# First level of a block-triangular inversion: two heads per VectorE operation, and the transposed copy made by TensorE and ScalarE in place of GpSimd

## The chip, the core and the metric

The kernel runs on one core of one Trainium2 chip. The metric is the device time of one execution in microseconds (us). TensorE (PE in the rows), VectorE (DVE), ScalarE (ACT), GpSimd (POOL) and SyncE (SP) each run their own instruction list and meet through semaphores, which the kernel sets and waits on by hand: `then_inc(sem(...), n)` adds n when an instruction is done, `wait_ge(sem(...), n)` holds an engine until the semaphore has reached n.

## The reference

The program is two layers of a small transformer over 8 sequences of 64 tokens with 256 features, all in 32-bit floats: cross-attention, a "short memory", and a sum over eight experts in the first layer, then cross-attention, self-attention and a routed expert layer in the second. The change lies in the short memory alone. With 64 tokens per sequence there is a single chunk, so the running state is zero and what is left of the reference for each of 4 heads is:

```
A0    = -where(strict, einsum('bnid,bnjd->bnij', wk, wk) * L, 0)
A     = inv(eye - A0)
intra =  where(strict, einsum('bnid,bnjd->bnij', rk, wk) * L, 0)
v_new = A @ v
o     = intra @ v_new
out   = out + (alpha * o) @ Wr.T
```

`eye - A0` is a 64x64 lower-triangular matrix with ones on its diagonal, one for each of the 32 pairs of sequence and head. Inverting these 32 matrices is the work around the change.

## The kernel before

The eight sequences lie in four tiles of 128 tokens (`NT` = 4), two sequences in a tile: one in partitions 0 to 63, one in partitions 64 to 127 (`halves`). So for each head h (`MH` = 4) the eight 64x64 matrices of a head fill an array of 128 partitions by 4 x 64 = 256 columns, and T, TT, MT, X, IT and the masks' products `CT[k]` are all such arrays, four heads each. `PS` is PSUM with its 8 banks; bank h holds the Gram matrix wk.wk of head h, bank 4 + h that of rk and wk. SBUF arrays of this stage are all cut out of one large tensor, so the trace calls each of them "arena".

The inverse is built by doubling: T holds the inverse of the diagonal blocks of size 2, 4, 8, ..., and TT its transpose. One level k takes, for each head, X = (CT[k]' T) in bank h, copied to SBUF by ScalarE (`b_x` releases it, `b_xsb` says it is done), then a product of X with TT in bank h and one with TT and X in bank 4 + h (`b_tx`), which VectorE subtracts from TT and T. There are five levels, k = 1 to 5 (`LEVELS` = 6). In a level TensorE first goes through the four heads with the first product and then through the four heads with the other two (on the last level with one). `product` (L901 to L907) issues eight 64x64 matmuls, each recorded as two instructions, so that one product of one head is 16 records on line L905.

Before the first level VectorE makes, head by head (L1737 to L1742): T = Gram x `low0g`, MT = Gram x `decayed`, then T = pick64 - T (`pick64` is the 64x64 identity in both halves), which releases `b_t`, and `CT[1]` = MT x mask `up1`, which releases `b_ct`. GpSimd waits for `b_t` of a head and makes TT of it in two operations (L643 and L645): MT x mask `up0`, then pick64 minus that; both raise `b_pool`. After the four heads GpSimd makes `CT[2]` to `CT[5]` (L648, 16 operations) and multiplies the four IT arrays by `decayed` (L652); IT is what ScalarE copied from banks 4 to 7 (L1392, `b_copied`). TensorE needs TT and the empty bank 4 + h only for the second products of level 1. TensorE, VectorE and ScalarE run the instructions in the order in which the code writes them. Behind the five levels come the products with v (L931) and with IT (L942), the output projection, a residual with its normalisation, and then the expert layer.

## Time and profile before

| | |
|---|---|
| Median of 3 runs | 892.08 us (889.93 to 894.46) |
| Time of the profiled execution | 891.09 us |
| Its span in the profile | 889.3 us |
| Mean granted TensorE clock of the span | 0.988 |
| TensorE, VectorE, ScalarE busy | 838.4, 517.6, 421.5 us |
| GpSimd busy | 103.8 us |
| Gram matrices to the start of the last product of level 1's first pass | 292.61 to 300.78 us |
| Five levels up to the products with v | to 327.86 us |

The span runs from the first to the last recorded instruction; the time of the execution has 1.8 us more around it. All times in rows are counted from the start of the span. "Granted clock" is the share of full speed that TensorE's clock was given: 1.00 is 2.4 GHz, 0.50 is 1.2 GHz, and a value between is a mean over a stretch that holds some of both.

### The profile page before, as it was taken

The numbers are of one execution on the slowest core, as the hardware profiler recorded it, in microseconds if no ns is written. First come the engines' busy times: TensorE is split into PE (matmuls) and PEld (weight loads), VectorE is DVE, ScalarE is ACT, GpSimd is POOL, SyncE is SP. The second block draws the span as 40 slices with busy tenths as digits, with TensorE's granted clock in tenths as the row PEclk, the third lists the DMA queues.
The fourth block names the chain that finished last, engine by engine and source line by source line (L and its number), as shares of the span: only waits on it lengthen the run. The fifth ranks groups of instructions, "written<-read, shape, count | busy, mean of one in ns | idle before, by whom it ended". The sixth has DMA issues, their size and how long they took to land.

```text
span 889.3 us, 20146 instructions
## 1 busy us (share of the span) xinstructions
PE 838.4 (94%) x7924; PEld 680.0 (76%) x7924; DVE 517.6 (58%) x1218; ACT 421.5 (47%) x853; POOL 103.8 (12%) x102
## 2 busy tenths in 40 slices
PE   7999999999889798999999999999989999879997
PEld 5888888888647796888888888885379957668785
DVE  6777887877537657555555555554356533675332
ACT  4666657667641224445455444443456542522221
POOL 1323331240000610000000000000011000400100
PEclk9999999999999899999999999999999999899999
DMA  8445664475180000303303303007326668033950
GB/s 319 173 144 197 232 217 168 161 261 179 48 355 1 3 4 0 140 3 141 143 0 141 141 8 134 0 0 248 130 93 240 247 252 341 13 131 117 377 235 25
DMA packets 26012, 128.15 MB, mean 144 GB/s; under 512 B 2376, under 2 KB 8416, under 8 KB 21856
## 3 DMA queue, kind: packets, MB, share of 16 engines
q1 hardware_dynamic: 24624, 110.87, 33.4%
q0 software_dynamic: 1328, 16.41, 4.7%
q8 instruction: 46, 0.75, 0.3%
q14 instruction: 14, 0.11, 0.0%
HBM read 126.75 MB, written 0.52 MB: 143 GB/s over the span
## 4 chain that ended last, share of the span: by engine, by line
PE 83%; DVE 9%; DMA 3%; ACT 2%; issue 2%; SPq 1%; DVEq 0%; ACTq 0%
PE PS L460 13%; PE PS L462 13%; PE PS L461 13%; PE PS L784 6%; PE PS L1229 3%; PE PS L905 3%; PE PS L796 3%; PE PS L773 3%; PE PS L1030 3%; PE PS L1241 3%; PE PS L1049 3%; PE PS L480 2%; PE PS L1018 2%; PE PS L1003 2%; DMA arena<-in_bias 2%
## 5 line engine op out<-in xcount | busy, mean ns | idle before, releaser
L1411 ACT CAST w_h<-arena 128x768 fp32r<-128x768 f32 x64 | 53.4, 835 | 124.8 <-PE PS L462 124.8
L1768 DVE TENSOR_TENSOR w_l<-arena,w_h 128x768 fp32r<-128x768 f32 x64 | 61.2, 957 | 86.7 <-ACT w_h L1411 86.6
L460 PE MATMUL PS<-xnT_h,w_h 128*128 128x512 f32 x256 | 99.7, 389 | 1.4 <-DVE xnT_l L454 1.4
L461 PE MATMUL PS<-xnT_l,w_h 128*128 128x512 f32 x256 | 99.6, 389 | 0.0
L462 PE MATMUL PS<-xnT_h,w_l 128*128 128x512 f32 x256 | 99.6, 389 | 0.0
L1613 DVE CUSTOM_DVE_ANT_0 arena<-PS,arena 128x512 f32<-128x512 f32 x128 | 86.8, 715 | 19.2 <-PE PS L773 18.0
L1309 ACT ACTIVATE arena<-arena 128x1024 f32<-128x1024 f32 x64 | 73.5, 1150 | 10.2 <-DVE arena L1613 10.1
L784 PE MATMUL PS<-consts,arena 128*128 128x128 f32 x512 | 68.3, 277 | 0.7 <-ACT arena L1314 0.4
L784 PEld LDWEIGHTS PS<-consts,arena 128*128 128x128 f32 x512 | 55.9, 141 | 10.6 <-issue 3.6
L1775 DVE TENSOR_TENSOR arena<-PS,arena 128x512 f32<-128x512 f32 x64 | 44.3, 692 | 29.4 <-PE PS L462 27.7
L460 PEld LDWEIGHTS PS<-xnT_h,w_h 128*128 128x128 f32 x256 | 48.0, 188 | 11.8 <-DVE xnT_l L454 1.8
L461 PEld LDWEIGHTS PS<-xnT_l,w_h 128*128 128x128 f32 x256 | 48.1, 188 | 9.9
L462 PEld LDWEIGHTS PS<-xnT_h,w_l 128*128 128x128 f32 x256 | 48.0, 188 | 9.9
L1620 DVE COPY arena<-PS 128x512 f32<-128x512 f32 x64 | 44.0, 688 | 16.9 <-PE PS L784 15.0
L460 PE MATMUL PS<-h_h,w_h 128*128 128x512 f32 x128 | 49.8, 389 | 0.0
L461 PE MATMUL PS<-h_l,w_h 128*128 128x512 f32 x128 | 49.8, 389 | 0.0
L462 PE MATMUL PS<-h_h,w_l 128*128 128x512 f32 x128 | 49.8, 389 | 0.0
L1314 ACT COPY arena<-PS 128x512 f32<-128x512 f32 x64 | 37.2, 584 | 24.8 <-PE PS L784 24.8
L661 POOL COPY tmp_tok<-arena 128x1024 f32 (+1 forms) x4 | 4.2, 1041 | 354.0 <-ACT arena L1451 334.0
L1780 DVE TENSOR_TENSOR h_l<-arena,h_h 128x512 fp32r<-128x512 f32 x64 | 43.8, 684 | 1.4 <-ACT h_h L1421 1.4
L1421 ACT CAST h_h<-arena 128x512 fp32r<-128x512 f32 x64 | 39.5, 617 | 4.8 <-DVE arena L1775 4.8
L1416 ACT ACTIVATE arena<-PS 128x512 f32<-128x512 f32 x64 | 38.3, 598 | 3.3 <-PE PS L462 3.1
(316 smaller groups left out, 1783.9 us busy)
## 6 DMA issues: line engine op xcount, KB each, us to landing
arena<-in_bias SPq DMA_DIRECT2D x64, 512.0 KB, 4.3
arena<-in_wall SPq DMA_DIRECT2D x8, 3072.0 KB, 10.0
arena<-in_wf SPq DMA_DIRECT2D x8, 2052.0 KB, 11.6
hT<-in_ctxT SPq DMA_DIRECT2D x12, 1024.0 KB, 6.0
arena<-in_ctxT SPq DMA_DIRECT2D x4, 1024.0 KB, 7.0
arena<-in_ctxG SPq DMA_DIRECT2D x4, 1024.0 KB, 5.1
hT<-in_ctxG SPq DMA_DIRECT2D x4, 1024.0 KB, 4.9
arena<-in_w SPq DMA_DIRECT2D x2, 1024.0 KB, 6.1
```

What stands on the lines that cost most here:

```text
L460: pe.matmul(out, a[0], b[0], start=start, stop=False)
L461: pe.matmul(out, a[0], b[1], start=False, stop=False)
L462: return pe.matmul(out, a[1], b[0], start=False, stop=stop)
L784: last = pe.transpose(PS[:, n, c * P:(c + 1) * P], ring[:, u, (4 * g + c) * P:(4 * g + c + 1) * P], C("ident"))
L1309: act.activation(ring[:, u, :], ring[:, u, :], ACT.Exp, bias=nmax0[:, 1, u:u + 1], scale=-1.0, accum_out=rsum0[:, u:u + 1]).then_inc(sem(" ...
L1411: act.copy(w_h[:, s % 4, :], stage[s // 8 % 2][:, s % 8, :]).then_inc(sem("c_wh"), 1)
L1421: act.copy(h_h[:, s % 4, :], hm[:, s % 2, :]).then_inc(sem("c_hh"), 1)
L1613: dve.tensor_tensor_reduce(out=ring[:, u, c], in0=bank(j), in1=ring[:, u, c], scale=-1.0, scalar=nmax0[:, 0, u:u + 1] if half else 3e38, o ...
L1620: dve.tensor_copy(pT[:, u % 4, 0:4, :].rearrange("p a b -> p (a b)"), bank(tile_bank("T", u, 0)))\
L1768: dve.tensor_tensor(w_l[:, s % 4, :], stage[s // 8 % 2][:, s % 8, :], wide(w_h[:, s % 4, :]), ALU.subtract).then_inc(sem("c_wl"), 1)
L1775: dve.tensor_tensor(hm[:, s % 2, :], bank(2 + s % 2), sg[:, s % 2, :], ALU.mult)\
L1780: dve.tensor_tensor(h_l[:, s % 4, :], hm[:, s % 2, :], wide(h_h[:, s % 4, :]), ALU.subtract)\
```

## The change

VectorE's loop over four heads becomes one over two pairs of heads: each of its four operations now covers the 512 columns of two heads, reads two PSUM banks at once where it reads the Gram matrices, and raises its semaphore by 2. GpSimd no longer makes TT; it starts its masks `CT[2]` to `CT[5]` once all four heads of `CT[1]` are there. TT comes from TensorE instead: eight more matmuls per head with T as the stationary operand and `pick64` as the moving one put T's transpose in bank 4 + h, as soon as `b_t` has come and ScalarE has taken the old contents out of that bank; ScalarE then copies it to TT. The second products of level 1 wait for that copy (`b_copied` 7 + h) in place of GpSimd's.

```diff
--- before.py
+++ after.py
@@ -638,11 +638,7 @@
             def masked(name):
                 return bcast(C(name), 1, (NT, S))
 
-            for h in range(MH):
-                pool.wait_ge(sem("b_t"), h + 1)
-                pool.tensor_tensor(TT[:, h], MT[:, h], masked("up0"), ALU.mult).then_inc(sem("b_pool"), 1)
-                pool.wait_ge(sem("b_pool"), 2 * h + 1)
-                pool.tensor_tensor(TT[:, h], masked("pick64"), TT[:, h], ALU.subtract).then_inc(sem("b_pool"), 1)
+            pool.wait_ge(sem("b_ct"), MH)
             for k in range(2, LEVELS):
                 for h in range(MH):
                     pool.tensor_tensor(CT[k][:, h], MT[:, h], masked(f"up{k}"), ALU.mult)\
@@ -910,15 +906,20 @@
                 for h in range(MH):
                     pe.wait_ge(sem("b_t"), 4 * (k - 1) + h + 1)
                     if k == 1:
+                        pe.wait_ge(sem("b_copied"), 3 + h)
+                        for t in range(NT):
+                            for r in halves:
+                                last = pe.matmul(PS[r, 4 + h, t * S:(t + 1) * S], T[r, h, t, :], C("pick64")[r],
+                                                 start=True, stop=True)
+                        last.then_inc(sem("b_x"), 1)
                         pe.wait_ge(sem("b_ct"), h + 1)
                     else:
-                        pe.wait_ge(sem("b_pool"), 2 * MH + MH * (k - 2) + h + 1)
+                        pe.wait_ge(sem("b_pool"), MH * (k - 2) + h + 1)
                     product(0, h, CT[k], T).then_inc(sem("b_x"), 1)
                 for h in range(MH):
                     pe.wait_ge(sem("b_xsb"), 4 * (k - 1) + h + 1)
                     if k == 1:
-                        pe.wait_ge(sem("b_pool"), 2 * h + 2)
-                        pe.wait_ge(sem("b_copied"), 3 + h)
+                        pe.wait_ge(sem("b_copied"), 7 + h)
                     last = product(0, h, X, TT)
                     if k < LEVELS - 1:
                         last = product(4, h, TT, X)
@@ -932,7 +933,7 @@
                                          start=True, stop=True)
                     if h == MH - 1 and t % 2:
                         last.then_inc(sem("b_vn"), 1)
-            pe.wait_ge(sem("b_pool"), 2 * MH + MH * (LEVELS - 2) + MH)
+            pe.wait_ge(sem("b_pool"), MH * (LEVELS - 2) + MH)
             for t in range(NT):
                 if t % 2 == 0:
                     pe.wait_ge(sem("b_vnsb"), t // 2 + 1)
@@ -1393,7 +1394,11 @@
                    .then_inc(sem("b_copied"), 1)
             for k in range(1, LEVELS):
                 for h in range(MH):
-                    act.wait_ge(sem("b_x"), 4 * (k - 1) + h + 1)
+                    if k == 1:
+                        act.wait_ge(sem("b_x"), 2 * h + 1)
+                        act.copy(TT[:, h].rearrange("p a b -> p (a b)"), PS[:, 4 + h, 0:NT * S])\
+                           .then_inc(sem("b_copied"), 1)
+                    act.wait_ge(sem("b_x"), 4 * k + h + 1 if k > 1 else 2 * h + 2)
                     act.copy(X[:, h].rearrange("p a b -> p (a b)"), PS[:, h, 0:NT * S]).then_inc(sem("b_xsb"), 1)
             for i in range(2):
                 act.wait_ge(sem("b_vn"), i + 1)
@@ -1734,12 +1739,17 @@
                .then_inc(sem("tr_sb"), 1)
             tiles = lambda ap: bcast(ap, 1, (NT, S))
             blocks = lambda b: PS[:, b, 0:NT * S].rearrange("p (t c) -> p t c", t=NT)
-            for h in range(MH):
-                dve.wait_ge(sem("b_gram"), 4 * (h // 2) + 1 + h % 2)
-                ch.add(dve.tensor_tensor(T[:, h], blocks(h), tiles(low0g[:, h, :]), ALU.mult))
-                ch.step(dve.tensor_tensor(MT[:, h], blocks(h), tiles(decayed[:, h, :]), ALU.mult))
-                dve.tensor_tensor(T[:, h], tiles(C("pick64")), T[:, h], ALU.subtract).then_inc(sem("b_t"), 1)
-                dve.tensor_tensor(CT[1][:, h], MT[:, h], tiles(C("up1")), ALU.mult).then_inc(sem("b_ct"), 1)
+            for hp in range(MH // 2):
+                two_heads = slice(2 * hp, 2 * hp + 2)
+                grams = PS[:, two_heads, 0:NT * S].rearrange("p h (t c) -> p h t c", t=NT)
+                per_head = lambda ap: bcast(ap[:, two_heads, :], 2, (2, NT, S))
+                per_tile = lambda ap: ap[:, two_heads].rearrange("p h t c -> p (h t) c")
+                mask = lambda name: bcast(C(name), 1, (2 * NT, S))
+                dve.wait_ge(sem("b_gram"), 4 * hp + 2)
+                ch.add(dve.tensor_tensor(T[:, two_heads], grams, per_head(low0g), ALU.mult))
+                ch.step(dve.tensor_tensor(MT[:, two_heads], grams, per_head(decayed), ALU.mult))
+                dve.tensor_tensor(per_tile(T), mask("pick64"), per_tile(T), ALU.subtract).then_inc(sem("b_t"), 2)
+                dve.tensor_tensor(per_tile(CT[1]), per_tile(MT), mask("up1"), ALU.mult).then_inc(sem("b_ct"), 2)
             for k in range(1, LEVELS):
                 for h in range(MH):
                     dve.wait_ge(sem("b_tx"), 4 * (k - 1) + h + 1)
```

How the instructions stand on an engine is shown below by the built program's order (names as in the trace; "waits" are the semaphores that an instruction waits for; x7 is seven more like it). VectorE, the four operations of one head and the first of the next head, before:

```order
L1739 TENSOR_TENSOR arena<-PS,arena 128x256 [waits b_gram]
L1740 TENSOR_TENSOR arena<-PS,arena 128x256
L1741 TENSOR_TENSOR arena<-consts,arena 128x256 [waits dve_own]
L1742 TENSOR_TENSOR arena<-arena,consts 128x256
L1739 TENSOR_TENSOR arena<-PS,arena 128x256 [waits b_gram]
```

and now, for the second pair of heads, where L1749 to L1752 are the same four operations over 512 columns, and L1756 is the update of TT in level 1:

```order
L1749 TENSOR_TENSOR arena<-PS,arena 128x512 [waits b_gram]
L1750 TENSOR_TENSOR arena<-PS,arena 128x512
L1751 TENSOR_TENSOR arena<-consts,arena 128x512 [waits dve_own]
L1752 TENSOR_TENSOR arena<-arena,consts 128x512
L1756 TENSOR_TENSOR arena<-arena,PS 128x256 [waits b_tx]
```

The four operations come twice now, and came four times before; VectorE hands over two heads at a time.

TensorE, the first products of the last two heads in level 1 and the second products of head 0, before (L905 is `product`):

```order
L905 MATMUL PS<-arena 64x64 [waits b_ct,b_t]
L905 MATMUL PS<-arena 64x64 x7
L905 MATMUL PS<-arena 64x64 [waits b_ct,b_t]
L905 MATMUL PS<-arena 64x64 x7
L905 MATMUL PS<-arena 64x64 [waits b_copied,b_pool,b_xsb]
L905 MATMUL PS<-arena 64x64 x15
```

and now, from the end of head 2 on (L901 is `product`, L912 the new products with the identity):

```order
L901 MATMUL PS<-arena 64x64 x7
L912 MATMUL PS<-consts,arena 64x64 [waits b_copied,b_t]
L912 MATMUL PS<-consts,arena 64x64 x7
L901 MATMUL PS<-arena 64x64 [waits b_ct]
L901 MATMUL PS<-arena 64x64 x7
L901 MATMUL PS<-arena 64x64 [waits b_copied,b_xsb]
L901 MATMUL PS<-arena 64x64 x15
```

A group of eight matmuls has moved in ahead of each first product, and the wait for `b_t` has gone to it; in the second products the wait for GpSimd (`b_pool`) is gone.

On ScalarE a copy to TT (L1399 of the new program) stands ahead of each of the first four copies to X (L1402); before, the four copies to IT were followed at once by the copies to X.

## Rows read from the trace of the kernel before

**Rows 1.** The page: the chain that ended last, by engine.

```profile
PE 83%; DVE 9%; DMA 3%; ACT 2%; issue 2%; SPq 1%; DVEq 0%; ACTq 0%
```

**Rows 2.** Chain in order of time, 285 to 345: start us, us, what.

```profile
300.30 0.35 DVE arena L1742
300.78 27.07 PE PS L905 x848
327.86 1.65 PE PS L931 x56
329.53 0.59 ACT arena L1400
```

**Rows 3.** Timeline of the first level; idle before an instruction in brackets.

```profile
293.34 0.42 DVE L1739 TENSOR_TENSOR arena<-PS,arena 128x256 f32<-128x256 f32 x1 [0.78 <-PE PS L896]
293.68 0.41 DVE L1740 TENSOR_TENSOR arena<-PS,arena 128x256 f32<-128x256 f32 x1
...
294.13 0.42 DVE L1741 TENSOR_TENSOR arena<-consts,arena 128x256 f32<-128x256 f32 x1
294.47 0.41 DVE L1742 TENSOR_TENSOR arena<-arena,consts 128x256 f32<-128x256 f32 x1
294.72 0.67 POOL L643 TENSOR_TENSOR arena<-arena,consts 128x256 f32<-128x256 f32 x1 [104.66 <-DVE arena L1741]
...
294.81 0.41 DVE L1739 TENSOR_TENSOR arena<-PS,arena 128x256 f32<-128x256 f32 x1
...
295.03 0.68 PE L905 MATMUL PS<-arena 64*64 64x64 f32 x16 [0.33 <-DVE arena L1742]
...
295.46 0.72 POOL L645 TENSOR_TENSOR arena<-consts,arena 128x256 f32<-128x256 f32 x1
295.59 0.88 DVE L1741 TENSOR_TENSOR arena<-consts,arena 128x256 f32<-128x256 f32 x1
295.75 0.37 ACT L1397 COPY arena<-PS 128x256 f32<-128x256 f32 x1 [0.37 <-PE PS L905]
...
298.86 1.12 PE L905 MATMUL PS<-arena 64*64 64x64 f32 x16 [1.18 <-DVE arena L1742]
...
299.42 0.89 DVE L1741 TENSOR_TENSOR arena<-consts,arena 128x256 f32<-128x256 f32 x1
```

**Rows 4.** Stretches: us, busy (x instructions) by engine, granted clock.

```profile
291.00:292.00 1.00, 0.35 (x4) 0.11 (x2) 0.72 (x2) 0.61 (x2) 0.00 (x0) 1.00 0.00 0
...
298.50:299.00 0.50, 0.14 (x3) 0.17 (x4) 0.50 (x3) 0.00 (x0) 0.50 (x1) 0.69 0.00 0
301.00:302.00 1.00, 1.00 (x23) 1.00 (x23) 0.00 (x0) 0.06 (x1) 0.92 (x3) 0.50 0.08 16
...
305.50:306.00 0.50, 0.50 (x23) 0.50 (x21) 0.50 (x2) 0.00 (x0) 0.50 (x2) 0.98 0.12 33
306.00:307.00 1.00, 1.00 (x42) 1.00 (x40) 0.67 (x3) 0.00 (x0) 1.00 (x3) 1.00 0.00 0
...
769.00:770.00 1.00, 0.00 (x0) 0.00 (x0) 0.97 (x2) 0.23 (x1) 0.00 (x0) 0.86 0.00 0
770.00:771.00 1.00, 0.32 (x2) 0.35 (x3) 1.00 (x2) 0.43 (x1) 0.00 (x0) 0.50 0.00 0
776.00:777.00 1.00, 1.00 (x34) 0.83 (x36) 0.00 (x0) 1.00 (x3) 0.00 (x0) 0.72 0.00 0
```

**Rows 5.** Timeline of the later levels: DVE, ACT, POOL and PE.

```profile
301.90 9.55 POOL L648 TENSOR_TENSOR arena<-arena,consts 128x256 f32<-128x256 f32 x16
...
315.76 0.42 DVE L1746 TENSOR_TENSOR arena<-arena,PS 128x256 f32<-128x256 f32 x1 [2.05 <-PE PS L905]
...
321.36 0.42 DVE L1746 TENSOR_TENSOR arena<-arena,PS 128x256 f32<-128x256 f32 x1 [2.05 <-PE PS L905]
...
327.62 1.97 PEld L931 LDWEIGHTS PS<-arena 64*64 64x64 f32 x64
```

**Rows 6.** The page, costliest groups: an operation of 512 columns.

```profile
L1775 DVE TENSOR_TENSOR arena<-PS,arena 128x512 f32<-128x512 f32 x64 | 44.3, 692 | 29.4 <-PE PS L462 27.7
```

## The prediction

> **What bounds the kernel now.** I read the chain that ended last first: TensorE holds 83% of the span and VectorE 9% [rows 1]. Then I followed the same chain in order of time around the change [rows 2]. Up to 300.65 us it runs over VectorE's sixteen operations, the first of which starts at 293.34 [rows 3], and from 300.78 over TensorE's line L905 without a gap to the products with v at 327.86; behind them it goes on over ScalarE and TensorE in turn, with nothing in it that waits for a transfer. So whatever ends the first level's preparation earlier, or lets L905 run faster, moves the rest of the program forward.
>
> The timeline then shows what the 7.3 us of VectorE are [rows 3]. In head 0 an operation of 256 columns takes 0.42 us, the next one starts 0.34 us after it where it needs no result, and 0.45 us after it where it does (293.68 to 294.13): 0.34 + 0.45 + 0.34 + 0.34 = 1.47 us a head. In the other three heads L1741 takes 0.88 or 0.89 us instead. GpSimd's L645 runs from 295.46 to 296.18, and L1741, started at 295.59, ends at 296.47: it lasts until 0.29 us after GpSimd's end, as if it had been held until then. Both read two arrays of SBUF, while L1739, which reads PSUM, takes 0.41 us beside L643 (294.81). So GpSimd costs 3 x 0.46 = 1.4 us here, and 4 x 1.47 + 1.4 = 7.3 us is the whole.
>
> The stretches by granted clock show a second loss [rows 4]. TensorE gets 1.00 until some moment after 298.5 and 0.50 from there; from the 0.69 of the half microsecond the fall is at 298.69, and from the 0.98 of 305.50 to 306.00 the rise is at 305.52. Before the fall it worked in pieces of 0.7 us once in 1.9 us [rows 3]. In these 6.8 us at 1.2 GHz the same 16 records take 1.12 us where they took 0.68 [rows 3], and a microsecond holds 23 records where later it holds 42 (those that overlap its edges are counted, so the ratio is not exactly 2) [rows 4].
>
> How fast L905 can go is read from its steady levels: VectorE's first update of a level starts at 315.76 and again at 321.36 [rows 5]. A level has 4 x 24 matmuls, 192 records, so 5.60 us / 192 = 29.2 ns a record, 0.47 us a product of a head at 2.4 GHz and 0.93 us at 1.2 GHz.
>
> **The change part by part.**
>
> *VectorE.* An operation of 512 columns takes 0.69 us where one operand is in PSUM [rows 6]; the next independent one I let start 0.08 us before its end, as for 256 columns, so after 0.61 us, and one that needs the result 0.04 us after its end. The pair waits for the Gram matrix of its second head, four records later than now, 0.06 us: first operation at 293.40, the second at 294.01, its end at 294.70, the third 294.74 to 295.43 (b_t, heads 0 and 1), the fourth 295.35 to 296.04 (b_ct). The second pair starts at 295.96 and gives b_t at 297.99 and b_ct at 298.60. With GpSimd idle the third operation is not held. CT[1] of head 3 is thus there at 298.60 and not at 300.65: 2.05 us earlier, of which 1.4 are GpSimd's and the rest the start of eight operations fewer. No row has a four-part pattern over two banks or two SBUF operands of 512 columns. Bounds: 0.84 us duration and 0.68 us spacing if doubling the columns doubles everything, which puts the end 0.6 us later; and from below the cost of the columns alone, 2 x (0.69 - 0.42) = 0.54 us for each of the eight, which puts it 0.8 us earlier. I take 0.69, since columns and engine are the same.
>
> *TensorE.* The new products are 4 x 16 records, 4 x 0.47 = 1.9 us at full clock. They use the same pair of 64x64 corners as L905, so its 29.2 ns holds; the nearest other price, 128 records of the Gram matrices in 2.09 us, is for four corners at once and would make them half as dear, 0.9 us less in all. From VectorE's end to TensorE's first matmul it is 0.15 us (294.88 to 295.03) [rows 3]. So: transposes of head 0 at 295.58 to 296.05, its product at 296.19 to 296.66, head 1 to 297.59, then idle; transposes of head 2 at 298.14 to 298.61, its product 298.75 to 299.22, transposes of head 3 to 299.69, its product to 300.15. Only one group of transposes and one product more than now stand behind the last hand-over, since those of heads 0 and 1 fall where TensorE was idle. Now the second products of level 1 start at 300.78 + 16 records at half clock, 301.71. They start at 300.15: **1.6 us** gained.
>
> *The clock.* TensorE now works 2 x 0.93 us in the 2.0 us from 295.58 on and, after 0.5 us of idleness, without a pause, where before it worked 0.7 us in every 1.9. I take it that the clock then stays at 1.00. Before, L905's second products run at half clock from 301.71 to 305.52, 3.8 us, which is work of 1.9 us: **1.9 us** gained. Nothing tells this from a row directly; the nearest is that the clock was 1.00 still at 291 to 292 us, where TensorE was busy 0.35 of the microsecond [rows 4], so that short gaps alone don't bring it down.
>
> *ScalarE* gets four copies of 0.37 us more. TT of head 3 is in PSUM at about 299.9, copied by 300.3, X of head 3 by 300.8; TensorE wants them when it comes to head 3, 3 x 0.93 us after 300.15, at 302.9. Hidden with 2 us to spare; with that cover gone a copy would cost 0.37 us. The copies to IT that must have emptied banks 4 to 7 run while VectorE makes the first pair.
>
> *GpSimd* loses its eight operations and starts its sixteen masks at about 298.7 rather than 301.90. They take 9.55 us [rows 5], 0.6 us each: CT[2] of head 0 is ready at 299.3, and level 2 asks for it at 300.15 + 4 x 0.93 = 303.9. Behind them nothing waits before the products with IT. The masks no longer meet an operation of VectorE with two SBUF operands, since the updates in the levels read PSUM.
>
> Sum: 1.6 + 1.9 = 3.5 us off the end of the levels, the products with v then start at 324.1 and not 327.62 [rows 5]. Nothing behind is fixed in time there, so all of it reaches the end: 891.09 - 3.5 = 887.6 us for the profiled execution, whose time is 1.0 us under the median; by the median 892.08 - 3.5 = **888.6 us**. That is 0.4%, and about 0.5% is what a measurement of this kernel can tell from no change.
>
> **The rivals.**
>
> *The clock falls all the same, where it falls now.* Then everything TensorE does from 298.69 to 305.52 takes twice its time; it would be issuing nearly without a pause there, so 3.4 us are lost and the gain is 3.5 - 3.4 = 0.1 us: 892.0 us. For it: between 294.7 and 295.6, and 297.8 and 298.1, TensorE is still idle, and half of its new work is of a kind whose effect on the clock no row shows alone. Against it: its busy share before 298.7 rises from a third to over two thirds. The Trainium skill has a rule that speaks for it: "TensorE: Matmul & The Clock Gate", section "Part 4: PE-mode transpose", says that a transposition in TensorE's transpose mode does not count as work for the clock in the same way as a product. By it the new groups would be as good as idle, the activity before the fall would be that of the kernel before, and the time would be 892.0 us; but the page speaks of the transpose mode, and here the groups are plain matmuls with an identity operand. No run yet shows whether it holds. 0.18.
>
> *The clock falls earlier, and it is slower.* VectorE now gives nothing to TensorE before 295.43, where head 0 came at 294.88; the idle time behind the Gram matrices grows from 0.4 to 0.9 us. If the clock fell there, at 295.6, and came back only at 305.5 as now, TensorE's 9.9 us from 295.6 would hold 170 records of the 960 to do, and the other 790 would end 23.1 us later, at 328.6 against 327.6: 1.0 us slower, 893.1 us. It decides from a rise later than about 303.5, for each microsecond at half clock costs 0.5. Against it: the longer and emptier gap before the Gram matrices left the clock at 1.00 [rows 4]. 0.05.
>
> *The gain comes, and a loss or a gain elsewhere hides or doubles it.* A second fall of the clock lies at 769.7, in an idle stretch of TensorE that ends at 770.7, and lasts to 776.6 [rows 4]: 5.9 us of work at half clock, worth 2.9 us. If shifting the program by 3.5 us lets it fall for less time, up to 2.9 us more are gained, 885.7 us; if for longer, or if a new one appears, some 2 us are lost, 890.6 us. 0.12.
>
> *The change doesn't do what it says:* the wide operations cost as much as two, and the products with the identity come late. With the bound above the gain is 3.5 - 0.6 = 2.9 us, which is inside the forecast. It is no case of its own.
>
> **How the numbers follow.** The forecast (clock stays) has 0.65, with 887.0 to 890.0 us as its own range: the bounds of VectorE's operations make the gain 2.9 to 4.3 us, and three runs spread over 4.5 us, so that a median moves by nearly 1 us of itself. The rivals have 0.18, 0.05 and 0.12. The range takes in the clock's rival with most of that spread, and the half of the last rival that lies nearer: 886.6 to 892.8 us. Faster by over 0.5% means under 887.6 us: a quarter of the forecast by measurement spread, and half of the last rival, together 0.22. Slower by over 0.5%, above 896.5 us, is reached by none of the cases alone, and 0.05 stands for what I did not see. The rest, 0.73, is within 0.5%.
>
> **What would show it.** Right: the third wide operation of the second pair at 0.7 us and not above; the last of VectorE's eight ending near 298.6; the second products of level 1 from 300.2; granted clock 1.00 from 295 to 306; products with v at 324.1. Wrong: a granted clock of 0.50 anywhere from 295 to 306 takes back 0.5 us for each microsecond; wide operations of 0.85 us or more; a wait of TensorE for ScalarE's copies in level 1, or for CT[2].

## The result and the profile after

The changed kernel takes 890.44 us (median of 22 runs, 886.05 to 894.42), the kernel before 893.18 us (22 runs, 888.70 to 897.79). The ratio is 0.997 with a 95% interval of 0.9955 to 0.9984: faster by 2.7 us, somewhere between 1.4 and 4.0. The forecast was 888.6 us, 3.5 us less than before.

Single runs of either kernel differ by 8 to 9 us, and part of that lies ahead of the change: the Gram matrices begin at 292.61 us in the profile of before and at 295.08 in that of after. So I read the stage from a start of its own, VectorE's first operation on a Gram matrix, to the first matmul with v. Called "the stage" below, it took 34.3 us before (293.34 to 327.68) and 31.1 us after.

The chain in order of time after the change, to be held against [rows 2]:

```profile
296.31 0.69 DVE arena L1749
...
300.30 0.70 DVE arena L1751
301.05 0.68 PE PS L912 x16
301.73 0.60 PE PS L901 x16
...
302.80 24.73 PE PS L901 x848
327.53 1.66 PE PS L932 x56
```

VectorE's part of the chain now runs from 296.31 to 300.99, and behind it the chain goes to TensorE: transposes of head 2, its product, transposes of head 3, and then the uninterrupted run of L901 (the product of head 3 and all that follows).

The timeline of the same kernel, which answers to [rows 3] and [rows 5]:

```profile
295.08 3.64 PE L892 MATMUL PS<-arena 64*64 64x64 f32 x128 [1.26 <-DVE arena L1738]
...
297.70 0.69 DVE L1751 TENSOR_TENSOR arena<-consts,arena 128x512 f32<-128x512 f32 x1
...
298.55 0.64 PE L912 MATMUL PS<-consts,arena 64*64 64x64 f32 x16
...
299.30 0.39 ACT L1399 COPY arena<-PS 128x256 f32<-128x256 f32 x1
...
301.76 9.54 POOL L644 TENSOR_TENSOR arena<-arena,consts 128x256 f32<-128x256 f32 x16 [109.60 <-DVE arena L1752]
...
302.17 0.63 PE L912 MATMUL PS<-consts,arena 64*64 64x64 f32 x16
...
302.63 24.90 PE L901 MATMUL PS<-arena 64*64 64x64 f32 x848
...
315.45 0.42 DVE L1756 TENSOR_TENSOR arena<-arena,PS 128x256 f32<-128x256 f32 x1 [2.05 <-PE PS L901]
...
321.05 0.42 DVE L1756 TENSOR_TENSOR arena<-arena,PS 128x256 f32<-128x256 f32 x1 [2.05 <-PE PS L901]
```

What the reader is to see: the wide operations take 0.69 us in both pairs, so L1751 is no longer stretched as L1741 was. TensorE's 16 new records take 0.64 us, and ScalarE copies them at 299.30. GpSimd starts at 301.76 and is not waited for. The product of head 3 starts at 302.17 + 0.47, so the second products start at 303.10, 6.79 us after VectorE's first operation. Before, they start at 301.66, with the 17th record of the run of L905 that begins at 300.78 [rows 2], and that is 301.66 - 293.34 = 8.32 us (the prediction worked out 301.71). A level still takes 5.60 us (315.45 to 321.05).

The stretches of after by granted clock, for [rows 4]:

```profile
294.00:295.00 1.00, 0.00 (x0) 0.00 (x0) 1.00 (x2) 0.92 (x2) 0.00 (x0) 1.00 0.00 0
295.00:296.00 1.00, 0.92 (x34) 0.92 (x37) 0.03 (x1) 0.00 (x0) 0.00 (x0) 0.56 0.00 0
298.00:299.00 1.00, 1.00 (x48) 1.00 (x40) 1.00 (x3) 0.24 (x1) 0.00 (x0) 0.73 0.00 0
...
305.00:306.00 1.00, 1.00 (x42) 1.00 (x38) 0.75 (x2) 0.00 (x0) 1.00 (x3) 1.00 0.00 0
```

The clock is back at 1.00 before 299 and stays there through the levels, as at 305. It did fall, but earlier: at 295.12, just after the Gram matrices had begun and behind a microsecond in which VectorE and ScalarE worked and TensorE did nothing (294 to 295). The change does not reach back to that place, and TensorE's pause of 1.26 us stands there in before too, without a fall. Of the twelve profiles whose instructions are the same up to there, four have the fall (after, wide_only, identity_twice, fill_transp_again), and what decides it stays open. The fall made the Gram matrices take 3.64 us where they took 2.1, and VectorE start 1.23 us after their start and not 0.73. It was over at 298.54, as TensorE's first group of the first level began (298.55).

### The profile page after: what moved, and what is told of

Read it like the earlier page. It is cut to its first block, busy times and chain, and to the rows that moved or that the text cites. A ratio compares the mean times of both kernels' runs of the same rounds, so it can differ in the third digit from the quotient of the medians.

```text
span 887.1 us, 20264 instructions
## 1 busy us (share of the span) xinstructions
PE 838.5 (95%) x7988; PEld 680.3 (77%) x7988; DVE 516.2 (58%) x1210; ACT 423.0 (48%) x857; POOL 98.1 (11%) x94
## 4 chain that ended last, share of the span: by engine, by line
PE 82%; DVE 8%; DMA 3%; issue 3%; ACT 2%; SPq 1%; DVEq 0%; ACTq 0%
PE PS L460 13%; PE PS L462 13%; PE PS L461 13%; PE PS L780 5%; PE PS L1230 3%; PE PS L1031 3%; PE PS L1050 3%; PE PS L901 3%; PE PS L1242 3%; PE PS L792 3%; PE PS L769 3%; DMA arena<-in_bias 3%; PE PS L480 2%; PE PS L1019 2%; PE PS L1004 2%
## 6 DMA issues: line engine op xcount, KB each, us to landing
arena<-in_wall SPq DMA_DIRECT2D x8, 3072.0 KB, 10.1
```

## The experiments

All were compared with the kernel before on the same chip, in 12 runs each where a ratio is given (after in 22). The interval of a ratio from 12 runs is some 4 us wide, so that most verdicts come from the profile of the stage, counted from VectorE's first operation (us):

| kernel | last VectorE operation ends | second products of level 1 start | stage | ratio to before |
|---|---|---|---|---|
| before | 7.30 | 8.32 | 34.34 | |
| before_again | 7.29 | 8.32 | 34.39 | |
| after | 5.29 | 6.79 | 31.06 | 0.997 (0.9955 to 0.9984) |
| after_again | 5.29 | 6.79 | 31.05 | |
| wide_only | 6.27 | 8.15 | 33.01 | 0.9998 (0.9975 to 1.0021) |
| tensor_tt_only | 5.94 | 6.63 | 32.15 | 0.9968 (0.9945 to 0.999) |
| gpsimd_later | 5.93 | 7.62 | 34.08 | 1.0003 (0.9984 to 1.0022) |
| pair_then_singles | 5.61 | 6.31 | 31.12 | 0.997 (0.9945 to 0.9994) |
| fill_matmul | 7.30 | 7.93 | 33.83 | 0.9986 (0.9961 to 1.0011) |
| fill_transpose | 7.33 | 7.96 | 32.39 | 0.9976 (0.9951 to 1.0001) |
| fill_transp_again | 7.31 | 8.07 | 32.34 | |
| after_filled | 5.29 | 6.84 | 32.31 | 0.9963 (0.9938 to 0.9987) |
| identity_twice | 5.28 | 7.98 | 32.43 | 0.9965 (0.9942 to 0.9988) |
| pair_singles_filled | 5.61 | 7.09 | 31.40 | 0.9977 (0.9952 to 1.0002) |

The second products start with the 17th record after head 3's first one, read record by record: 0.47 to 0.52 us behind it at full clock, 0.86 to 0.88 at half. In gpsimd_later they have a start of their own (301.65). How long a stretch at half clock really takes is seen from VectorE's updates of TT in level 1, between which TensorE does the two second products of a head, 32 records. Before:

```profile
303.64 0.42 DVE L1746 TENSOR_TENSOR arena<-arena,PS 128x256 f32<-128x256 f32 x1 [3.01 <-PE PS L905]
...
305.35 0.42 DVE L1746 TENSOR_TENSOR arena<-arena,PS 128x256 f32<-128x256 f32 x1 [0.95 <-PE PS L905]
```

and after:

```profile
304.25 0.42 DVE L1756 TENSOR_TENSOR arena<-arena,PS 128x256 f32<-128x256 f32 x1 [2.65 <-PE PS L901]
...
305.18 0.42 DVE L1756 TENSOR_TENSOR arena<-arena,PS 128x256 f32<-128x256 f32 x1 [0.18 <-PE PS L901]
```

That is 1.71 us at a granted clock of 0.50 against 0.93 us at 1.00, or 53 ns a record against 29: half the clock made these products 1.83 times as long, not twice.

**before_again and after_again**: the two kernels once more.

> The kernel before once more, for a second profile. If the fall of the clock in the first level follows from TensorE's pauses there, it is at 0.50 again for some us between 297 and 308 us, and the second products of level 1 start at 7.9 us or later after VectorE's first operation. If the first profile caught an accident, 1.00 throughout, products with v at 32.2 us and not 34.3 after it, and the clock's part of the predicted gain (1.9 us) isn't there in most runs.

The timeline of before_again, and its stretches by clock:

```profile
299.40 0.43 DVE L1739 TENSOR_TENSOR arena<-PS,arena 128x256 f32<-128x256 f32 x1 [0.79 <-PE PS L896]
...
301.65 0.88 DVE L1741 TENSOR_TENSOR arena<-consts,arena 128x256 f32<-128x256 f32 x1
...
304.89 0.96 PEld L905 LDWEIGHTS PS<-arena 64*64 64x64 f32 x16 [1.30 <-DVE arena L1741]
```

```profile
304.00:305.00 1.00, 0.07 (x2) 0.10 (x4) 1.00 (x3) 0.14 (x1) 0.64 (x2) 0.93 0.00 0
...
311.00:312.00 1.00, 1.00 (x30) 1.00 (x28) 0.59 (x2) 0.00 (x0) 1.00 (x2) 0.66 0.06 16
```

Though the program had reached this point 6 us later, the stage has the same length within 0.05 us, L1741 the same 0.88 us, and the clock falls again in the first level, between the second and the third product, at 304.86, and comes back at 311.68, 12.3 us after VectorE's first operation (305.52 - 293.34 = 12.2 in the first profile). It is no accident of one profile.

> The changed kernel once more. My theory: granted clock 1.00 from VectorE's first wide operation to the products with v, whatever happens before it; a fall at the Gram matrices, as in the first profile, comes or not by the moment. Second products of level 1 at 6.8 us; products with v at 31.1 us, or up to 1.3 us later with pauses in the supply of instructions as in tensor_tt_only. Rival: a fall within the first level, as before.

The timeline of after_again:

```profile
294.80 1.96 PEld L892 LDWEIGHTS PS<-arena 64*64 64x64 f32 x128 [1.50 <-DVE arena L1738]
...
295.59 0.69 DVE L1749 TENSOR_TENSOR arena<-PS,arena 128x512 f32<-128x512 f32 x1 [0.84 <-PE PS L892]
...
301.86 24.82 PEld L901 LDWEIGHTS PS<-arena 64*64 64x64 f32 x848
...
326.59 1.54 PEld L932 LDWEIGHTS PS<-arena 64*64 64x64 f32 x50
```

The stage is 31.05 us long, and here the Gram matrices had full clock as well (128 weight loads in 1.96 us, VectorE's start 0.79 us after theirs). So the stage's gain of 3.3 us is there in both pairs of profiles; what comes ahead of it varies.

**wide_only**: the pairs of heads without the other part. The kernel before with this loop on VectorE:

```diff
+            for hp in range(MH // 2):
+                two_heads = slice(2 * hp, 2 * hp + 2)
...
-            for h in range(MH):
-                dve.wait_ge(sem("b_gram"), 4 * (h // 2) + 1 + h % 2)
```

> One part alone: VectorE's pairs of heads, with GpSimd still making TT. Times from VectorE's first operation on the Gram matrices (before: second products of level 1 start at 8.4 us, after: 6.8 us). My theory, that GpSimd's two-operand work holds VectorE: GpSimd now starts after the pair's third operation, meets operations of the second pair and holds one or two of them by 0.3 to 0.7 us each; second products at about 7.0 us at full clock, VectorE's last operation at 5.5 to 6.0 us. TensorE still pauses for over 2 us between the pairs, so some of the stage should be at half clock. Rival (the wide operations bring nothing, only the smaller load on GpSimd does): second products at 8 us or later.

The timeline of wide_only at the second pair, and its clock:

```profile
298.42 0.63 POOL L643 TENSOR_TENSOR arena<-arena,consts 128x256 f32<-128x256 f32 x1
298.46 1.14 DVE L1746 TENSOR_TENSOR arena<-consts,arena 128x512 f32<-128x512 f32 x1
299.13 1.05 POOL L645 TENSOR_TENSOR arena<-consts,arena 128x256 f32<-128x256 f32 x1
299.52 1.21 DVE L1747 TENSOR_TENSOR arena<-arena,consts 128x512 f32<-128x512 f32 x1
...
300.88 4.84 PE L905 MATMUL PS<-arena 64*64 64x64 f32 x112 [2.43 <-DVE arena L1747]
```

```profile
300.00:301.00 1.00, 0.12 (x2) 0.15 (x4) 0.73 (x1) 0.00 (x0) 1.00 (x2) 0.75 0.00 0
301.00:302.00 1.00, 1.00 (x21) 1.00 (x23) 0.00 (x0) 0.00 (x0) 0.92 (x3) 0.50 0.00 0
```

GpSimd's L643 starts at 298.42, 0.04 us ahead of VectorE's L1746, which then lasts 1.14 us instead of 0.69; L1747, beside L645, lasts 1.21 us. Each of the two ends 0.55 us after GpSimd's operation beside it (299.60 against 299.05, 300.73 against 300.18), and the second pair ends 1.0 us later than in after. TensorE had nothing to do from 298.45 to 300.88 (idle for 2.43 us), the clock fell at 300.5, and both products of the pair ran at half speed. So the hold and the clock came as in my theory, but its times did not: VectorE's last operation ended at 6.27 us, not by 6.0, and the second products started at 8.15 us and not at 7.0, where the rival had put them (8 or later). Of the 1.15 us, 0.8 are the two products at half clock, 0.87 us each against 0.47, and the rest is VectorE's.

The stage is 1.3 us shorter than before's, yet its second products start only 0.17 us sooner. The rest is the clock, which was at 0.50 for 3.4 us in the first level here (300.49 to 303.90) and for 6.8 us in both profiles of before. That the shorter fall belongs to the pairs is not shown by one profile, and the time of the program shows no gain at all.

**tensor_tt_only**: TT from TensorE and ScalarE, with VectorE's loop as it was. The changed kernel with:

```diff
-            for hp in range(MH // 2):
...
+            for h in range(MH):
+                dve.wait_ge(sem("b_gram"), 4 * (h // 2) + 1 + h % 2)
```

> The other part alone: VectorE goes head by head as before, TT comes from TensorE and ScalarE. No GpSimd beside VectorE, so a head costs 1.47 us and the last operation ends 6.0 us after the first one's start (before 7.3, after 5.0). Behind the last hand-over stand one group of transposes and one product, not two products, so the second products of level 1 start at 6.7 us, no later than in the change itself (6.8). If that holds, the pairs of heads gave nothing here and all of the gain is the one part's. Rival: the wide operations carry half the gain, second products at 7.5 us or later. TensorE works 0.93 of every 1.47 us, granted clock 1.00 from VectorE's first operation on unless it fell before.

Second products at 6.63 us: earlier than in the changed kernel itself. With the pairs VectorE is through 0.65 us sooner (5.29 against 5.94), but then hands over two heads, of which TensorE has a transposition and two products still to do; head by head only 0.9 us of work stand behind the last hand-over. So the pairs gave nothing beside the other part, as far as the start of the second products goes. The stage was yet 1.1 us longer than after's, at a granted clock of 1.00 throughout. The weight loads of tensor_tt_only show where:

```profile
300.28 4.86 PEld L901 LDWEIGHTS PS<-arena 64*64 64x64 f32 x162
305.41 3.80 PEld L901 LDWEIGHTS PS<-arena 64*64 64x64 f32 x127 [0.27 <-issue]
309.40 11.30 PEld L901 LDWEIGHTS PS<-arena 64*64 64x64 f32 x380 [0.18 <-issue]
321.01 5.38 PEld L901 LDWEIGHTS PS<-arena 64*64 64x64 f32 x179 [0.31 <-issue]
```

There are pauses that nothing in the program asks for ("issue"), of 0.18 to 0.31 us and more that the rows merge; between the first two there are 127 loads. One of 1.05 us lay within head 0's product (up to 297.40), where TensorE had time to spare. What is known of them is told at the end. Without those in the levels the stage would have been 6.63 + 24.27 = 30.9 us by estimate, with after's time from the second products to v, so it does not show that the pairs were worth anything there either.

**gpsimd_later**: the kernel before, where GpSimd begins TT only after `b_ct` has reached 4.

```diff
-            for h in range(MH):
-                pool.wait_ge(sem("b_t"), h + 1)
+            pool.wait_ge(sem("b_ct"), MH)
+            for h in range(MH):
```

> The kernel before with one edit: GpSimd begins TT only when VectorE is through with all four heads. It tells what GpSimd's work beside VectorE costs. If it holds VectorE, L1741 takes 0.42 us in every head and the last operation ends 5.96 us after the first one's start, 1.4 us earlier than before (7.31); if the stretched L1741 has another cause, 0.88 us stays. TT of head 3 is then there some 6 us after that, later than TensorE wants it (1.4 us a head against 0.93 us of second products), so up to 2.5 us of the gain go into a new wait of TensorE for GpSimd in level 1. Time of the program within 0.2% of before.

Its timeline, the last head and the start of the second products:

```profile
299.20 0.43 DVE L1741 TENSOR_TENSOR arena<-consts,arena 128x256 f32<-128x256 f32 x1
...
301.51 0.63 POOL L643 TENSOR_TENSOR arena<-arena,consts 128x256 f32<-128x256 f32 x1
...
301.65 4.64 PE L905 MATMUL PS<-arena 64*64 64x64 f32 x82 [0.43 <-ACT arena L1397]
```

L1741 takes 0.42 or 0.43 us in all four heads and VectorE ends at 5.93 us: what stretched it was GpSimd's work, 1.4 us in all. Of that the second products start 0.70 us sooner. The rest went partly into the new wait, 0.43 us until GpSimd's L645 ended TT of head 0 at 301.55, and partly to the clock, which fell at 299.6 and came back at 306.4, 12.4 us after VectorE's first operation: at half clock TensorE needs 1.7 us a head and GpSimd 1.4, so it held TensorE no further, against my expectation of up to 2.5 us. The stage is 0.3 us shorter, the time as before. The run tells one thing more: with VectorE's hand-overs 1.46 us apart TensorE's pauses shrank from 1.2 to 0.8 us, and the clock fell all the same. In tensor_tt_only the hand-overs are as far apart, TensorE has the products with the identity besides, and it stayed at 1.00.

**identity_twice**: the changed kernel with each group of products with the identity made twice.

```diff
-                        for t in range(NT):
+                        for _ in range(2):
+                            for t in range(NT):
```

> The changed kernel with each group of products with the identity made twice. It doubles the suspected cost of TensorE's new work: head 0, 1 have slack, so behind the last hand-over of VectorE comes at most 0.47 us for head 3 and 0.33 us for head 2 (0.14 us of pause ahead of its product is used up): second products of level 1 at 7.6 us against 6.8. If TensorE's new work were hidden, 6.8.

TensorE's rows of identity_twice:

```profile
298.75 1.11 PE L913 MATMUL PS<-consts,arena 64*64 64x64 f32 x32
299.68 0.65 PE L901 MATMUL PS<-arena 64*64 64x64 f32 x16
300.15 1.12 PE L913 MATMUL PS<-consts,arena 64*64 64x64 f32 x32
301.08 1.12 PE L901 MATMUL PS<-arena 64*64 64x64 f32 x32
```

The transposes of heads 2 and 3 (298.75 and 300.15) now take 0.93 us each where they took 0.47, and the second products start at 7.98 us, 1.2 later than in after and not 0.8 as expected. VectorE had given head 2 free at 298.25, but TensorE was busy with head 1 until 298.75, 5.2 us after VectorE's first operation; in after it could begin at 4.7 (301.05). The clock had been at 0.50 from 292.7 to 296.1, when heads 0 and 1 came. So TensorE's new work is not hidden: what lies behind VectorE's last hand-over costs its full time, and the slack of the first pair is worth less than a doubled group.

**pair_then_singles**: VectorE's heads grouped 2, 1, 1.

```diff
-            for hp in range(MH // 2):
-                two_heads = slice(2 * hp, 2 * hp + 2)
+            for first, n in ((0, 2), (2, 1), (3, 1)):
+                two_heads = slice(first, first + n)
```

> The changed kernel with VectorE's heads grouped 2, 1, 1 in place of 2, 2. VectorE's last operation ends 0.4 us later (2.56 + 1.47 + 1.54 = 5.57 us after its first start, now 5.04), but TensorE has one group of transposes and one product behind it, not two products: second products of level 1 at 6.35 us against 6.8. The program 0.4 us faster than the change if the clock behaves alike, which the times can't resolve; the profile's stage can. Rival (what counts is when VectorE is done): 0.4 us slower, second products at 7.2.

Its timeline at the last head:

```profile
300.40 0.68 PE L912 MATMUL PS<-consts,arena 64*64 64x64 f32 x16
...
300.88 2.33 PE L901 MATMUL PS<-arena 64*64 64x64 f32 x65
```

VectorE ends 0.3 us later than in after, and head 3's product starts at 300.88, 5.84 us after VectorE's first operation, so the second products at 6.31: 0.5 us sooner. What counts is when TensorE is through, not VectorE. The stage is 31.12 us all the same, since pauses in the supply of instructions (told at the end) took that half microsecond back, and the ratio is the change's own.

**fill_matmul**: the kernel before, with unused matmuls in TensorE's pauses.

```diff
+    def fill(pe, b, n):
+        for _ in range(n):
+            pe.matmul(PS[:, b, D:2 * D], C("ident"), consts[:, 0:D], start=True, stop=True)
...
+                    if k == 1 and h < MH - 1:
+                        pe.wait_ge(sem("b_copied"), 3)
+                        fill(pe, 4, 2)
```

> The kernel before, with two idle-time matmuls (128x128 by 128x256, result unused, four records) behind each of the first three products of level 1, where TensorE waited 1.2 us for VectorE. It adds 0.86 us of work to each pause and moves nothing else. If pauses in the first level bring the clock down, it is 1.00 from 293 to 328 us, the last first-pass product takes 0.68 us and not 1.12, and the second products of level 1 start at 7.9 us after VectorE's first operation (8.4 before), the products with v at 32.2 us (34.3 before). Rival (the clock falls at moments that have nothing to do with these pauses): half clock somewhere in the stage all the same, no gain.

Granted clock 1.00 throughout and second products at 7.93 us, as expected, 0.4 sooner than before. But the stage became only 0.5 us shorter and not 2, because of pauses of this kind:

```profile
305.47 3.75 PEld L909 LDWEIGHTS PS<-arena 64*64 64x64 f32 x125 [1.00 <-issue]
309.40 3.81 PEld L909 LDWEIGHTS PS<-arena 64*64 64x64 f32 x128 [0.18 <-issue]
```

The one ahead of 305.47 alone is 1.0 us long.

**fill_transpose and fill_transp_again**: as fill_matmul, with eight transpositions (`pe.transpose`) in each pause.

```diff
-            pe.matmul(PS[:, b, D:2 * D], C("ident"), consts[:, 0:D], start=True, stop=True)
+            for i in range(2):
+                pe.transpose(PS[:, b, D + i * P:D + (i + 1) * P], consts[:, i * P:(i + 1) * P], C("ident"))
...
-                        fill(pe, 4, 2)
+                        fill(pe, 4, 4)
```

> As fill_matmul, with eight transpositions (128x128, result unused) in place of the two matmuls in each pause, about the same busy time. Tests the rule that a transposition in TensorE's transpose mode doesn't keep the clock up. By the rule the granted clock falls to 0.50 at about the place where it fell before and the stage stays at 34 us; if it counts like any other work, 1.00 throughout and 32.2 us, as with fill_matmul.

> fill_transpose once more. If transpositions count as work for the clock, 1.00 from 293 to 328 us again; if the first profile was luck and the rule holds, 0.50 somewhere between 297 and 308 us.

The timeline of fill_transpose (its whole stage is at 1.00), and the stretches by clock of fill_transp_again:

```profile
298.46 1.09 PE L359 MATMUL PS<-consts 128*128 128x128 f32 x8
...
301.70 0.68 PE L910 MATMUL PS<-arena 64*64 64x64 f32 x16 [0.21 <-DVE arena L1750]
...
303.62 1.58 PE L910 MATMUL PS<-arena 64*64 64x64 f32 x47 [0.22 <-DVE arena L1750]
```

```profile
298.00:299.00 1.00, 1.00 (x31) 1.00 (x24) 0.97 (x3) 0.63 (x2) 0.67 (x1) 0.53 0.02 8
299.00:300.00 1.00, 1.00 (x12) 0.86 (x8) 0.97 (x4) 0.39 (x2) 0.89 (x2) 1.00 0.00 0
...
304.00:305.00 1.00, 1.00 (x42) 1.00 (x40) 0.00 (x0) 0.37 (x1) 1.00 (x3) 1.00 0.00 0
```

L359 are the fillers; from 298.46 to 303.62 TensorE alternates between them and the products. In both profiles the clock is 1.00 from the first filler on. In the second one it was at 0.50 when the stage began, from a fall at the Gram matrices as in after, rose at 298.94 just ahead of the first filler (299.07), and stayed up. The fillers move nothing else forward, and these two runs have almost no pauses (0.2 us and none in the levels), so they price the clock: from 34.34 us to 32.39 and 32.34, 2.0 us.

**after_filled and pair_singles_filled**: the same matmuls in the pauses of the changed kernel and of pair_then_singles.

```diff
+            fill(pe, 7, 1)
             tr_pe(pe, 4, tmp_tok, 4)
+            fill(pe, 7, 2)
             pe.wait_ge(sem("tr_sb"), 8)
...
+            pe.wait_ge(sem("b_copied"), 3)
+            fill(pe, 4, 1)
             for k in range(1, LEVELS):
                 for h in range(MH):
+                    if k == 1 and h == 2:
+                        pe.wait_ge(sem("b_copied"), 6)
+                        fill(pe, 7, 1)
```

> The changed kernel with unused matmuls in all of TensorE's pauses from the projection of v to head 2: one ahead of the transpositions of the normalised keys, two ahead of the Gram matrices, one behind them, one behind head 1's product. In the profile after, the clock fell at 295.1, at the first Gram matrices, and came back at 298.5. If pauses do that, the clock is now 1.00 from 290 to 328 us and the span from the first Gram matrix to the products with v is 31.7 us (32.2 in the profile after), and the program some 0.5 to 1 us faster than the change. Rival: the fillers are issued too slowly and delay the Gram matrices or head 0 by up to 0.4 us each.

> The two best parts together: VectorE's heads grouped 2, 1, 1 and unused matmuls in TensorE's pauses from the projection of v to head 2. Second products of level 1 at 6.3 us after VectorE's first operation as in pair_then_singles, granted clock 1.00 from 290 to 328 us, first Gram matrix to the products with v 31.5 us if the instructions come without pauses, up to 33 if they come with those seen in after_filled. The program 0.5 us faster than the change at best, which the times can't tell from it; if the pauses in the supply of instructions decide, no faster than the change.

Both had full clock at the Gram matrices and in the stage. after_filled took 33.10 us from the first Gram matrix to the products with v, against 32.3 in after, 31.8 in after_again and the 31.7 expected: 1.2 us of pauses in the levels ate what the clock gave. Since eight of the twelve profiles without fillers have full clock at the Gram matrices too, these two don't show that the fillers kept it up there. In pair_singles_filled the Gram matrices to v took 32.18 us, and the second products came at 7.09 us and not at 6.3. A pause of 0.27 us delayed head 0, but most of it was a filler in the wrong place: with heads grouped 2, 1, 1 TensorE has no pause ahead of head 2, and the filler held it from 301.82 to 302.45, when its T had been there since 301.09. With medians of 888.69 and 892.01 us and such intervals neither is shown to beat the change, nor is any other version here.

## Why the prediction was right, and where it wasn't

*VectorE.* Right in its numbers: durations of 0.69 us, a spacing of 0.61, the last operation's end at 5.29 us (forecast 5.20), and GpSimd's stretch of L1741 gone, with gpsimd_later as the proof of its cause. The step "2.05 us earlier, of which 1.4 are GpSimd's and the rest the start of eight operations fewer" is true of VectorE and misleading for the whole: tensor_tt_only has no pairs and starts the second products 0.16 us sooner. What the saved starts gave came back as a larger last hand-over. The prediction priced the parts only together, where this can't be seen.

*TensorE.* "1.6 us gained" up to the second products: measured 8.32 - 6.79 = 1.53, and the same in the second pair of profiles. Only part of it is the earlier hand-over, though. Head 3's first product starts 1.12 us sooner (300.78 - 293.34 = 7.44 against 302.63 - 296.31 = 6.32), and the other 0.41 us are the clock, for that product takes 0.88 us at half clock and 0.47 at full. The identity products cost 0.47 us a head as worked out. From VectorE's third operation to the transposes it was 0.06 us in the second pair (300.99 to 301.05), not 0.15.

*The clock.* "1.9 us gained": from the second products to v it took 26.02 us before and 24.27 after, 1.75. The step's idea holds, shown by the fillers: with TensorE's pauses filled in the old kernel the clock stays up in three profiles of three, and with the pauses left it fell in the first level in four of four (before, before_again, gpsimd_later, wide_only). In the five unfilled profiles with TT from TensorE it did not fall there (after, after_again, tensor_tt_only, pair_then_singles, identity_twice). By gpsimd_later the earlier hand-overs alone were not enough for that.

The size is off by 0.15 us because the prediction took half the clock for twice the time. The products took 1.83 times as long, as shown above, so the 3.86 us from 301.66 to 305.52 held work of 2.11 us, and 1.75 us were lost, which is what was measured. The prediction had this in its rows, 42 records in a microsecond against 23 [rows 4], and put the difference from 2 down to the edges.

With head 3's product the clock brought 0.41 + 1.75 = 2.2 us of the stage's gain and the earlier hand-over 1.1. The fillers, which move nothing else forward, gave 2.0 us. So about two thirds of the gain are the clock's, more than the forecast's 1.9 of 3.5 says.

*ScalarE and GpSimd.* Hidden, as worked out: TT of head 3 is copied at 302.85 + 0.37 in after, and wanted at 303.10 + 3 x 0.93 = 305.9; level 2 starts at 306.8, and GpSimd had the first four masks by 301.76 + 4 x 0.6 = 304.2.

*The rule on transpositions.* The rival that the clock falls all the same did not come true: it stayed at 1.00 in the first level of both profiles of the changed kernel, whose new groups are plain matmuls. The Trainium skill ("TensorE: Matmul & The Clock Gate", "Part 4: PE-mode transpose") says that the transpose mode does not count as busy time for the clock in the same way, by which the clock would have fallen in fill_transpose. The measurement decides: in two profiles of two, eight transpositions of 128x128 in each pause kept it at 1.00 as matmuls did. The rival of an earlier fall did happen in its beginning (after, at the Gram matrices, and not in after_again), but the clock came back at 298.54, 2.2 us after VectorE's first operation, and the point from which it would have decided lay 10.1 us after it (303.5 - 293.4).

*A fall elsewhere.* The later fall, at 769.7 us in before, lasted 6.8 us there and in after_again, and 3.4 us in before_again and in after. It varies between two profiles of one kernel, so that no gain or loss there can be put down to the change.

*The sum.* 3.5 us forecast for the stage, 3.3 measured twice. (Counted from the first Gram matrix it is 0.06 us less in the undisturbed profile after_again, since VectorE waits for the second head's, as worked out.) The program's medians differ by 2.7 us with 1.4 to 4.0 as the interval, so that nothing else is needed to explain them, but nor can they confirm the tenths. The absolute time came out 1.8 us above the 888.6 forecast, and 1.1 of it is that the kernel before has its median at 893.18 over 22 runs, where the forecast began from the 892.08 of three.

## What to carry to other kernels

Before batching operations on an engine that hands its results over, count what the receiver still has to do behind the last hand-over: here four cheap starts saved were paid back by a hand-over twice as large. Where one operation is stretched and always ends a little after another engine's, suspect that the two hold each other up, and try it by moving the other engine's work away, as gpsimd_later did; but see who needed its result. And where TensorE works in short bursts, the second half of a gain may lie in the clock: price the stretch behind the pauses, not the pauses, and take what half the clock costs from rows at both levels (here 1.83 times) and not from the ratio of the clocks.

## What the runs showed of the hardware that was not expected

*Pauses at about every 128th weight load.* In long straight runs of 64x64 matmuls some programs pause for 0.17 to 1.0 us at full clock. In tensor_tt_only they follow 127 loads (305.41 to 309.40) and in fill_matmul 125 and 128. A load and a matmul are two instructions, so that is 256 of them, and in tensor_tt_only's stretch from 300 to 327 us the instruction queue brought 7 packets of 0.11 MB together, 16 KB each, one per 3.9 us. The Trainium skill, "Advanced Engine Details and Errata", "ISA Cache", gives a cache line of 16 KB for 256 instructions, which agrees. That the pauses are TensorE waiting for its code is argued from these numbers and not shown: after and before fetch as much in a window as long (8 and 7 packets) without a pause. Why they have none in the same run of 848 records, while four programs that differ by a few instructions (pair_then_singles, after_filled, tensor_tt_only, fill_matmul) lose 0.5 to 1.6 us in the levels, isn't settled; where a block ends in the code may be the difference, and no run varied that alone. It made two experiments lose what they had gained.

*The hold between GpSimd and VectorE* was seen only on operations of VectorE with two operands in SBUF: L1739 beside L643, one operand in PSUM, took 0.41 us in every head, and so did all updates of the levels beside GpSimd's masks. And it depended on who was first. L1742 of before has two operands in SBUF as well, but began at 296.39, 0.16 us ahead of GpSimd's L643: it took its usual 0.41 us, and L643 took 0.75 us, where in gpsimd_later, with no VectorE beside it, it takes 0.63.
